# Attention, two-layer block: both weightings of a key tile side by side in TensorE's order for the first four key tiles

## Chip, cores and metric

One core of one Trainium2 chip runs the whole program. The metric is the device time of one execution in microseconds (us), as the median of several runs. Engines by the profile's names: PE is TensorE's matmul (PEld its weight loads), DVE is VectorE, ACT is ScalarE, POOL is GpSimd, SP is SyncE.

## What is computed

The reference is two layers of a mixed network (attention, a clustered dense layer, a selective scan, a small mixture of experts), each with a residual sum and layer norms. The change lies in the attention alone, which for 2 batches of 1024 tokens, 32 heads of 16 values each, is

```python
q = rotary((x @ wq).reshape(b, s, H, HD))      # likewise k; v without rotary
scores = einsum('bqhd,bkhd->bhqk', q, k) / sqrt(HD)
scores = where(causal, scores, finfo.min)
probs = softmax(scores, axis=-1)
out = einsum('bhqk,bkhd->bqhd', probs, v).reshape(b, s, d)
```

## The kernel before, in words

The 64 pairs of batch and head are taken as 8 groups of 8 heads; a group is two **quads** of 4 heads, so 16 quads follow one another. In a quad the 1024 keys are 8 tiles of 128, and the 1024 queries are two halves of 512; causality drops the pairs in which all keys are later than all queries. That leaves 12 pairs of key tile and half (`VALUE_UNITS`): tiles 0 to 3 with both halves, tiles 4 to 7 with the second half alone.

While quad Q is computed, other work for quad Q+1 goes on in between. The order of all of it is written out by hand as two strings, `FIRST` for the first quad of a group and `SECOND` for the second. Every engine walks the same string (`walk`) and does only its own part of each letter:

- **S**, a score unit (38 in a quad; lines 427, 430): PE multiplies keys by queries into one of three PSUM slots, with a second product (line 430) that adds the causal mask where needed; ACT then takes the exponential into `probs` (line 520). PE may write a slot only after the exponential of three units before.
- **M**, a maximum unit (38; lines 394, 397): PE multiplies queries by keys of the *next* quad into one of two PSUM banks; DVE then reduces it to row maxima (line 594). PE may write a bank only after the reduction of two units before.
- **P**, a projection chunk (line 361) for the next group: 16 in a `FIRST` string, 8 in a `SECOND` one. Four of them fill one bank, ACT copies it out (letter a, line 472, in `FIRST`), and the next four wait for that copy.
- letters b, d, e, f, g, h: rotary and the split into three bf16 parts on DVE, POOL and ACT, in `FIRST` alone; t, v, w: turning the values, in `SECOND` alone.
- **T**, the turning of the maxima (lines 405 and 601 to 613), which waits for all 38 reductions.
- **W**, a **weighting** unit (12; line 441): for one key tile and one half, PE multiplies the probabilities of four heads by the values, with each head in its own 32 columns of the array: 4 heads in 2 passes, 8 matmul instructions, 32 columns of weights. W0 is tile 0 with the first half, W1 tile 0 with the second half, W2 and W3 are tile 1, W4 and W5 tile 2, W6 and W7 tile 3; W8 to W11 are tiles 4 to 7. They are 512, 512, 384, 512, 256, 512, 128, 512 columns wide up to W7.

Since PE works through its queue in order, the string decides what stands between two units. A unit that waits for a PSUM bank holds up all that stand behind it. `probs` has two buffers, by odd and even tile, so the exponentials of tile j wait for the weighting of tile j-2 with the same half. After W6 and after W11, the last for a half, ACT copies that half's sums out (line 531). In the last two quads there is no next group, so P and the rotary letters do nothing, and in the last quad the maximum units fall away too. Quads 4 to 11 are a loop of two turns.

Of the kernel before, what the change touches and what calls it, by code (L numbers as in the profile page):

```python
# [73 lines left out]

FIRST = "SMMPMMPMPMSMSMPMaSSbSPMMSSdSePMMfPMPgMhWaSbSPMSMdPMePMSfPgMMhaSbWWMSPMdeSSSMPMfgPMMPhaSbSMWSSMSMdSeMfSWgWMShSSMMSWSMMMSMWTSWSSSSWSSWW"
SECOND = "SPPSSSPSPMSMvSSMSMWSMSMSSMSMSMWMMtMwSMWMSMSMSMPMMWMMSSMWMSMSSMSMPMMPMMWMMPMSMSSMSMSMWMSWTSSWvSSStSWSwWW"
PROJECT = "PPPPab" + "PPPPdaebfgh" * 3 + "PPPPdvefgh" + "twPPPPvtw"
ORDERS = (FIRST, SECOND)  # L80
NSC, NW = len(SCORE_UNITS), len(VALUE_UNITS)
# [1826 lines left out]
```

## Time and profile before

| what | value |
|---|---|
| runs shown | 2284.85, 2285.04, 2286.21 us (median 2285.04) |
| profiled execution | 2285.66 us, of which the profile's span is 2283.9 us |
| PE busy | 1931.1 us (85%), 7500 matmuls |
| DVE busy | 1692.8 us (74%) |
| ACT busy | 1169.0 us (51%) |
| L441, the weightings | 1536 matmuls, 160.0 us busy |
| L594, the maxima | 432 and 176 reductions, 271.3 and 105.9 us busy |
| L520, the exponentials | 608, 316.0 us busy |

Busy times of PE overlap inside one line, since matmuls are pipelined: the distance from one start to the next start is what a matmul costs the engine, and that is what is read from the timelines below. The span holds all stages; the attention quads lie at about 102 to 777 us from its start. Times in the rows are us from the span's start, and idle times stand in square brackets with what ended them. A row of a timeline merges neighbours of one kind, so its second number runs to the end of the last of them.

### The profile page before, as it was taken

The page shows a single profiled execution, that of the slowest core. Times are in us where ns is not written, and L with a number is a line of the kernel's source. Part 1 is how long each engine was busy: PE and PEld are TensorE (multiplying, and loading weights), DVE is VectorE, ACT ScalarE, POOL GpSimd, SP SyncE. Part 2 cuts the span into 40 slices and gives each one's busy share as a digit, 9 for nine tenths or more (in the row PEclk, how much of TensorE's full clock was granted, in tenths as well). Part 3 has the DMA queues.
Part 4 walks back from the last instruction along what each step waited for, and adds up shares of the span by engine and source line. Part 5 has one row for each costly group of instructions (what it writes and reads, how often), then busy time and mean ns, then how long its engine had stood idle before and what let it go on. Part 6 is the DMA issues. An engine that isn't in the chain of part 4 may idle for free. (4 is left out here: it accounts for less than half of the span.)

```text
span 2283.9 us, 29490 instructions
## 1 busy us (share of the span) xinstructions
PE 1931.1 (85%) x7500; PEld 815.3 (36%) x7500; DVE 1692.8 (74%) x2531; ACT 1169.0 (51%) x2435; POOL 986.3 (43%) x775
## 2 busy tenths in 40 slices
PE   5699999899999569857888888888898777758997
PEld 3244444344443135423333233333333222214543
DVE  5578678477677037574899989998999899963554
ACT  3166566565665423146677666666766654431111
POOL 1000000000000011120799989998999889961211
PEclk9799999999999779979999999999999898989999
DMA  4353253352350352022400040004000300013210
GB/s 153 70 89 77 51 89 72 58 89 52 58 94 7 72 148 67 5 73 75 181 29 28 19 181 21 26 28 176 28 28 23 152 16 9 9 48 146 86 67 28
DMA packets 89158, 155.66 MB, mean 68 GB/s; under 512 B 14703, under 2 KB 52335, under 8 KB 84288
## 3 DMA queue, kind: packets, MB, share of 16 engines
q1 hardware_dynamic: 89023, 154.08, 25.1%
q8 instruction: 59, 0.97, 0.2%
q14 instruction: 76, 0.61, 0.1%
HBM read 119.47 MB, written 34.08 MB: 67 GB/s over the span
## 5 line engine op out<-in xcount | busy, mean ns | idle before, releaser
L1383 POOL TENSOR_TENSOR hc<-hs,work 128x512 f32<-128x512 f32 x512 | 671.0, 1331 | 87.0 <-DVE hs L1483 78.8
L1161 PE MATMUL ps<-hc,identity 128*128 128x512 f32 x1024 | 549.0, 644 | 112.7 <-POOL hc L1383 103.0
L1326 ACT ACTIVATE ps<-dts,na 128x512 f32<-128x512 f32 x512 | 346.9, 684 | 208.1 <-DVE hs L1483 206.2
L520 ACT ACTIVATE probs<-ps 128x512 f32<-128x512 f32 (+1 forms) x608 | 316.0, 577 | 242.6 <-PE ps L430 148.4
L1161 PEld LDWEIGHTS ps<-hc,identity 128*128 128x128 f32 x1024 | 184.2, 198 | 459.9 <-POOL hc L1383 318.1
L1483 DVE TENSOR_TENSOR_SCAN hs<-ps,state,dbx 128x512 f32<-128x512 f32 x256 | 317.8, 1275 | 15.2 <-ACT ps L1326 11.4
L1483 DVE TENSOR_TENSOR_SCAN hs<-ps,dbx 128x512 f32<-128x512 f32 x256 | 305.0, 1212 | 13.4 <-ACT state L1282 5.6
L636 POOL TENSOR_TENSOR t_sin<-q_swap,cos_sin 128x512 f32<-128x512 f32 x32 | 41.6, 1300 | 615.1 <-DVE q_swap L557 615.1
L594 DVE TENSOR_REDUCE mx<-ps 128x1 f32<-128x512 f32 (+3 forms) x432 | 271.3, 666 | 34.5 <-PE ps L394 19.0
L394 PE MATMUL ps<-k,q 96*128 96x512 bf16 (+3 forms) x768 | 228.7, 340 | 18.6 <-DMA q<-split_parts 10.4
L1457 DVE TENSOR_TENSOR dbx<-ps,work 128x1024 f32<-128x1024 f32 x192 | 231.5, 1206 | 12.0 <-ACT ps L1277 12.0
L594 DVE TENSOR_REDUCE nm<-ps 128x1 f32<-128x384 f32 (+3 forms) x176 | 105.9, 640 | 162.1 <-PE ps L397 160.8
L427 PE MATMUL ps<-q,k 99*128 99x512 bf16 (+3 forms) x768 | 211.1, 329 | 15.9 <-DMA q<-m_parts 6.2
L361 PE MATMUL ps<-xnT,w 128*128 128x512 f32 (+1 forms) x384 | 202.7, 621 | 12.1 <-DMA w<-in_w_qkv 5.3
L441 PE MATMUL ps<-probs,va 128*32 128x512 f32 (+3 forms) x1536 | 160.0, 499 | 5.2 <-ACT probs L520 4.7
L1371 POOL TENSOR_TENSOR dbx<-u_sb,work 128x512 f32<-128x512 f32 x128 | 162.4, 1269 | 0.0
L394 PEld LDWEIGHTS ps<-k,q 96*128 96x128 bf16 x768 | 75.8, 100 | 173.6 <-DVE mx L594 90.5
L819 POOL TENSOR_TENSOR work<-x_sb,up 128x512 f32<-128x512 f32 x16 | 20.2, 1263 | 263.8 <-DVE up L853 263.8
L1653 PE MATMUL ps<-t_wo,t_y 128*128 128x512 f32 x256 | 114.3, 601 | 21.5 <-DMA t_y<-y_d 21.5
L1139 PE MATMUL ps<-scan_in,wzr 128*128 128x512 f32 x256 | 131.1, 607 | 0.0
L1125 PE MATMUL ps<-scan_in,wxr 128*128 128x512 f32 x256 | 116.9, 600 | 2.7 <-ACT scan_in L1343 2.7
L427 PEld LDWEIGHTS ps<-q,k 99*128 99x128 bf16 x768 | 73.0, 98 | 115.9 <-ACT probs L520 58.5
(178 smaller groups left out, 2410.8 us busy)
## 6 DMA issues: line engine op xcount, KB each, us to landing
work<-bc_d SPq DMA_DIRECT2D x32, 1024.0 KB, 10.3
split_parts<-parts SPq DMA_DIRECT2D x32, 384.0 KB, 5.4
k<-split_parts SPq DMA_DIRECT2D x96, 128.0 KB, 4.6
q<-split_parts SPq DMA_DIRECT2D x96, 128.0 KB, 4.4
wxr<-in_w_in SPq DMA_DIRECT2D x32, 256.0 KB, 2.7
wzr<-in_w_in SPq DMA_DIRECT2D x32, 256.0 KB, 2.6
y_d<-yo SPq DMA_DIRECT2D x32, 256.0 KB, 2.1
t_y<-y_d SPq DMA_DIRECT2D x4, 2048.0 KB, 10.0
```

What stands on the lines that cost most here:

```text
L361: mm = pe.matmul(pr_ps, w3[:, par, w, k, :], xnT[:, k, tokens(base, tb)], start=(k == 0), stop=(k == KC - 1))
L394: mm = pe.matmul(bank[:, y * w:y * w + w], q6[0:QK, head, i * P:i * P + P], k6[0:QK, head, BLK * p:BLK * p + w], start=True, stop=not diag)
L427: mm = pe.matmul(slot[:, y * w:y * w + w], k6[:, head, j * P:j * P + P], q6[:, head, hi - w:hi], start=True, stop=not diag)
L441: mm = pe.matmul(o_ps[VW * h:VW * h + VW, lo:hi], va[:, j, VW * h:VW * h + VW], probs[:, j % 2, h, lo:hi], start=(j == 0), stop=(n in COPY ...
L520: act.activation(probs[:, j % 2, h:h + heads, hi - w:hi], st_ps[u % SLOTS][:, 0:heads * w].rearrange("p (x n) -> p x n", x=heads), ACT.Exp ...
L594: dve.tensor_reduce(out, bank[:, 0:heads * w].rearrange("p (x n) -> p x n", x=heads), AX.X, ALU.max, negate=True).then_inc(a.max_rd, 1)
L1161: pe.matmul(ps[:, PY, :], keep.ident[:], hc[:, n % HC_RING, :], start=False, stop=(n == NS - 1)).then_inc(s.ys, 1)
L1326: act.activation(ps[:, PDA + DA_SLOT[n], :], dts[:, par, :], ACT.Exp, scale=col(na, m, n)).then_inc(s.da, 1)
L1371: pool.tensor_tensor(dbx[:, n % RING, :], u_sb[:], bcb[:, n, :], ALU.mult).then_inc(s.dbp, 1)
L1383: pool.tensor_tensor(hc[:, n % HC_RING, :], hs[:, n % RING, :], bcb[:, NS + n, :], ALU.mult).then_inc(s.hc, 1)
L1457: dve.tensor_tensor(dbx[:, n % RING:n % RING + 2, :], u.unsqueeze(1).broadcast_to([P, 2, BLK]), bcb[:, n:n + 2, :], ALU.mult).then_inc(s.d ...
L1483: dve.tensor_tensor_scan(hs[:, n % RING, :], ps[:, PDA + DA_SLOT[n], :], dbx[:, n % RING, :], 0.0 if zero_start else col(state, m, n), ALU ...
```

## The change

Only the two strings differ. In both, the letter of W0, W2, W4 and W6 is taken from its place and put directly in front of W1, W3, W5 and W7. W8 to W11 stay, and so does the order of all other letters among themselves.

```diff
-FIRST = "SMMPMMPMPMSMSMPMaSSbSPMMSSdSePMMfPMPgMhWaSbSPMSMdPMePMSfPgMMhaSbWWMSPMdeSSSMPMfgPMMPhaSbSMWSSMSMdSeMfSWgWMShSSMMSWSMMMSMWTSWSSSSWSSWW"
-SECOND = "SPPSSSPSPMSMvSSMSMWSMSMSSMSMSMWMMtMwSMWMSMSMSMPMMWMMSSMWMSMSSMSMPMMPMMWMMPMSMSSMSMSMWMSWTSSWvSSStSWSwWW"
+FIRST = "SMMPMMPMPMSMSMPMaSSbSPMMSSdSePMMfPMPgMhaSbSPMSMdPMePMSfPgMMhaSbWWMSPMdeSSSMPMfgPMMPhaSbSMWWSSMSMdSeMfSgWWMShSSMMSSMMMSMWWTSWSSSSWSSWW"
+SECOND = "SPPSSSPSPMSMvSSMSMSMSMSSMSMSMWWMMtMwSMMSMSMSMPMMWWMMSSMMSMSSMSMPMMPMMWWMMPMSMSSMSMSMMSWWTSSWvSSStSWSwWW"
```

In `FIRST`, W0 moves from between M14 and S9 to behind S13, where W1 and W2 stood side by side; W2 moves from there to behind M27, in front of W3; W4 had only the letter g between itself and W5, which is not PE's; W6 moves from between S28 and S29 to behind M37, in front of W7. In `SECOND`, W0 moves from behind M3 to behind M8, W2 from behind M12 to behind M18, W4 from behind M21 to behind M29, and W6 from behind M36 to behind S30. ACT's copy of the first half's sums moves with W6. The counts that PE's waits use are made from the strings by `reads_behind`, so they follow by themselves. No instruction and no DMA is added or taken away.

## Rows read from the trace of the kernel before

**Rows 1.** Windows: a FIRST and a SECOND quad, then the last two quads.
```profile
275.70:321.84 46.14, 44.91 (x294) 19.76 (x290) 36.76 (x67) 28.28 (x54) 5.07 (x4) 1.00 0.58 107
321.84:361.14 39.30, 39.10 (x281) 17.38 (x281) 24.59 (x43) 23.71 (x45) 0.00 (x0) 1.00 0.20 38
713.02:750.75 37.73, 33.07 (x261) 13.59 (x258) 24.50 (x43) 21.45 (x42) 0.00 (x0) 1.00 0.05 9
750.75:777.20 26.45, 24.14 (x180) 7.75 (x176) 0.00 (x0) 20.76 (x41) 0.00 (x0) 0.94 0.06 11
```

**Rows 2.** Timeline of PE, SECOND quad at 321.84, W0 and S12.
```profile
329.05 1.07 PE L441 MATMUL ps<-probs,va 128*32 128x512 f32 x8
330.05 0.34 PE L427 MATMUL ps<-q,k 99*128 99x384 bf16 x1
...
331.18 0.38 PE L427 MATMUL ps<-q,k 99*128 99x512 bf16 x1
331.40 0.33 PE L394 MATMUL ps<-k,q 96*128 96x384 bf16 x1
```

**Rows 3.** Timeline of PE: W4 and W5 joined, then W4 alone.
```profile
307.87 0.38 PE L427 MATMUL ps<-q,k 99*128 99x512 bf16 x1
308.18 1.50 PE L441 MATMUL ps<-probs,va 128*32 128x256 f32 x16
309.61 0.39 PE L394 MATMUL ps<-k,q 96*128 96x512 bf16 x1
...
342.88 0.64 PE L441 MATMUL ps<-probs,va 128*32 128x256 f32 x8
343.45 0.39 PE L394 MATMUL ps<-k,q 96*128 96x512 bf16 x1
```

**Rows 4.** Timeline of DVE, SECOND quad: reductions around the four moved units.
```profile
330.71 2.90 DVE L594 TENSOR_REDUCE nm<-ps 128x1 f32<-128x384 f32 x5 [0.84 <-PE ps L397]
335.50 1.28 DVE L594 TENSOR_REDUCE mx<-ps 128x1 f32<-128x512 f32 x2
337.17 2.71 DVE L594 TENSOR_REDUCE mx<-ps 128x1 f32<-128x512 f32 x4 [0.39 <-PE ps L394]
341.69 1.99 DVE L594 TENSOR_REDUCE mx<-ps 128x1 f32<-128x512 f32 x3 [0.29 <-PE ps L394]
352.82 0.68 DVE L594 TENSOR_REDUCE mx<-ps 128x1 f32<-128x512 f32 x1
```

**Rows 5.** Timeline of ACT: S9's exponential behind W0; the copy in front of P8.
```profile
330.48 0.49 ACT L520 ACTIVATE probs<-ps 128x384 f32<-128x384 f32 x1 [0.44 <-PE ps L430]
...
289.45 0.58 ACT L472 ACTIVATE q_raw<-ps 128x512 f32<-128x512 f32 x1
```

**Rows 6.** Timeline of PE: M13, M23 and M37 of the SECOND quad.
```profile
336.74 0.39 PE L394 MATMUL ps<-k,q 96*128 96x512 bf16 x1
...
343.89 0.38 PE L394 MATMUL ps<-k,q 96*128 96x512 bf16 x1
...
353.70 0.39 PE L394 MATMUL ps<-k,q 96*128 96x512 bf16 x1
```

**Rows 7.** Timelines, FIRST quad at 275.70: P8; DVE's M33, M34; M36; W7; T0.
```profile
290.71 1.07 PE L361 MATMUL ps<-xnT,w 128*128 x2
...
312.08 1.49 DVE L594 TENSOR_REDUCE mx<-ps 128x1 f32<-128x512 f32 x2
...
313.62 0.39 PE L394 MATMUL ps<-k,q 96*128 96x512 bf16 x1 [0.36 <-DVE mx L594]
...
314.60 1.06 PE L441 MATMUL ps<-probs,va 128*32 128x512 f32 x8
315.74 0.28 PE L405 MATMUL ps<-identity,nm 128*32 128x128 f32 x1
```

**Rows 8.** Timelines of DVE and ACT behind W0 in the last two quads.
```profile
725.00 3.78 DVE L594 TENSOR_REDUCE mx<-ps 128x4 f32<-128x512 f32 x6 [1.30 <-PE ps L397]
...
758.52 2.75 ACT L520 ACTIVATE probs<-ps 128x384 f32<-128x384 f32 x6 [1.80 <-PE ps L430]
```

## The prediction

> **What bounds the kernel now.** I read the windows by quad first, then the timelines of PE, DVE and ACT side by side around each moved unit. The chain of waits on the page ends in the last stage and says nothing of the attention.
>
> In a middle `FIRST` quad PE is busy 44.91 of 46.14 us, in a `SECOND` one 39.10 of 39.30 [rows 1], at a granted clock of 1.00. So PE looks like the bound, and whatever shortens PE's stream should shorten the quad. DVE is busy 36.76 and 24.59 us, ACT 28.28 and 23.71 [rows 1]: over a whole quad both have room. But the letters are not spread evenly. Within a run of S and M letters PE is held by two short queues: an M may start only when the reduction two before it is done, an S only when the exponential three before it is done. PE needs 0.22 us for a 512-wide product (331.18 to 331.40 [rows 2]); one reduction takes 0.68 us, and two in a row 1.28, so they follow one another every 0.60 [rows 4]. So where M letters stand close, DVE is slower than PE, and the units in between, the weightings among them, fill the difference. The reader should look at the idle times of DVE and ACT just behind a weighting: 0.84 us of DVE behind W0 and 0.39 behind W2 [rows 4], 0.44 of ACT behind W0 [rows 5]. There PE was the late one. Where the next product starts right after a reduction's end, DVE is late.
>
> **What a join saves.** No instruction goes. A lone 512-wide weighting holds PE 1.00 us (329.05 to 330.05 [rows 2]) and comes 0.09 late, since 307.87 to 308.18 is 0.31 [rows 3] where the same 512-wide product otherwise takes 0.22. So it costs 1.09. W4 alone, 256 wide, takes 0.57 (342.88 to 343.45 [rows 3]), with the 0.09 it is 0.66. W4 and W5 side by side take 1.43 (308.18 to 309.61 [rows 3]), with one 0.09 it is 1.52, against 1.09 + 0.66 = 1.75: a join saves 0.23 us. Put as a ledger: a moved unit leaves its old place, worth 1.09 us (W0), 0.66 (W4), and midway and beyond by the same slope 0.88 (W2) and 0.45 (W6); at its new place it takes 0.23 less: 0.86, 0.65, 0.43, 0.22.
>
> In a `SECOND` string all four units stood alone, so there are 4 new joins. In a `FIRST` one W2 was joined to W1 and W4 to W5 already, so there are 2. Over 8 groups that is 48 joins, 48 x 0.23 = 11.0 us, if PE alone sets the pace.
>
> The Trainium skill says, on the page TensorEngine Tiling (Array Packing), in its Key Properties, that a change of tiling mode drains TensorE. The trace agrees in kind: the 0.09 and the rest of the 0.23 sit at the change from full-width to 32-column products. By that rule alone the sum is the whole 11.0 us (the first rival).
>
> **What the old place gives back.** When a unit leaves, PE reaches the next letters earlier by its cost, but only as far as their banks and slots are free. The shortest distance from a reduction's end to the product that it frees is 0.05 us (312.08 + 1.49 = 313.57 to 313.62 [rows 7]). For each place I take the smallest room up to the new place. Its bounds are 0 and the full cost.
>
> `SECOND` quad:
> - W0 of 1.09. S12 uses S9's slot. S9's exponential can start earlier by ACT's idle 0.44 [rows 5] plus the 0.08 by which neighbours overlap (as two reductions take 1.28 and not 1.36); it ended at 330.97, S12 started at 331.18 [rows 2, 5], so 0.21 - 0.05 = 0.16 more. It gives 0.68. DVE's room, 0.84, is larger. Taken at the new place 0.86: **+0.18**.
> - W2 of 0.88. M13's own room is 336.74 less the end of M11's reduction (335.50 + 0.68) less 0.05 = 0.51 [rows 4, 6]; behind it M15 waits for M13's reduction, which can move by 0.39 + 0.08 = 0.47 [rows 4]. Gives 0.47, takes 0.65: **+0.18**.
> - W4 of 0.66. M23 started at 343.89 [rows 6], M21's reduction ended at 341.69 + 1.99 = 343.68 [rows 4]: gives 0.16, takes 0.43: **+0.27**.
> - W6 of 0.45. M37 started at 353.70 [rows 6], M35's reduction ended at 352.82 + 0.68 = 353.50 [rows 4]: gives 0.15, takes 0.22: **+0.07**.
>
> Together +0.70 us. It isn't made good within the quad, since behind a block DVE has run dry and starts again with PE (0.29 us idle behind W3 [rows 4]).
>
> `FIRST` quad: behind W0 the projection chunk P8 waits for ACT's copy of the bank, which ended at 289.45 + 0.58 = 290.03; P8 started at 290.71 [rows 5, 7]. It gives 0.68 - 0.05 = 0.63 of 1.09. W0 takes 0.86 in front of W1. W2 goes from one joined place to another, 0.65 each: 0. So +0.23. W6: PE already waits 0.36 for DVE at M36 [rows 7], and DVE's two reductions before take 1.49 in place of 1.28 [rows 7], so there is room for 0.21; W6 takes 0.22 in front of W7. T0 stood 315.74 - 314.60 = 1.14 behind W7's start, 0.14 more than a weighting's 1.00 [rows 2, 7], and that wait is now hidden. 0.23 - 0.21 + 0.22 - 0.14 = **+0.10**.
>
> Last two quads: in quad 14, without P and rotary, DVE sat idle 1.30 us behind W0 [rows 8], so all of 1.09 comes back; about -0.4 of the 2 x 0.23 possible. In quad 15 the exponentials set the pace, and ACT was idle 1.80 us behind W0 [rows 8]; S9 to S14 now run on without it, but the block of two behind S14 makes ACT wait later. Between 0 and -1.8; I take the middle, -1.
>
> Sum: 7 x 0.70 + 7 x 0.10 - 0.4 - 1 = **+4.2 us**. The 7 quads of a kind show the same distances. Against the profiled execution's 2285.66 us that gives 2289.9, and since the median of the runs shown lies 0.6 lower, 2289.3. A letter whose room I have not looked at can only add, so I take 2289.6. ACT's copy of half a quad's sums, which moves with W6, falls into ACT's idle time before S31 and costs nothing; the DMAs are the same and later only by these shifts.
>
> **Rivals.**
> 1. *PE alone sets the pace* and every join pays: 2285 - 11.0 = 2274. For it: PE's busy share, and a join's clean price. Against it: the small rooms at M23, M37 and S12, and M36 that waits already. It decides once the old places give back over 2.16 us a `SECOND` quad, where I find 1.46. Anything faster by over 0.2% counts here: 0.11.
> 2. *The lateness is made good*: DVE and ACT finish earlier in front of each block, and waits behind it (M36, T0) shrink by as much: about 2285, within 2 us. Against it stands DVE's idle time behind the blocks. 0.20.
> 3. *The cover is lost in full*: S and M letters chained over ACT and DVE together leave no room, and the old places give nothing: `SECOND` +2.16, `FIRST` 0.86 + 0.22 - 0.14 = +0.94, over 8 groups +24.8: 2310. Idle of 0.84 and 0.44 behind W0 speaks against all of it; a part, over +8 us, has 0.10. To it belongs the clock: over the last quad, where PE waits for ACT, the granted clock is 0.94 against 1.00 before [rows 1], some stretch at the half level; more waits could bring that into the middle quads.
>
> The Trainium skill's page TensorE: Matmul & The Clock Gate (Part 1) says that an idle TensorE falls to half clock. The trace agrees for the last quad; the waits that I expect, at most 0.43 us in one place, are near the 0.36 that a full-clock quad holds already.
>
> **How the numbers follow.** My forecast, a loss of 2 to 8 us (2287 to 2293), has 0.59. A measurement of this kernel can tell about 0.2%, 4.6 us, from no change, so slower means over 2289.6 us, which cuts the forecast in two. Slower: 0.35 of the forecast and the 0.10 of rival 3, 0.45. Same: 0.24 and 0.20, 0.44. Faster: 0.11. The range 2282 to 2296 leaves out rival 1 and the far part of rival 3.
>
> **What the profile after would show.** Rows of 16 weightings where rows of 8 stood, W0 and W1 holding PE for 1.8 to 1.9 us together. DVE's 0.84 and 0.39 behind M3 and M12 gone or small, PE's starts at M8, M23 and M37 right behind a reduction's end; a `SECOND` quad of about 40.0 us, a `FIRST` one of about 46.2. If `SECOND` quads come out under 39 us, the room was larger than I read, and the forecast is wrong. If they exceed 41, a wait that I have not seen sits in front of a block.

## The result, and the profile after

| | median of the runs | lowest to highest | profiled execution |
|---|---|---|---|
| before | 2284.94 us (6 runs) | 2284.69 to 2288.62 | 2285.66 us |
| after | 2295.44 us (6 runs) | 2287.69 to 2297.70 | 2287.69 us |

The changed kernel takes 1.0038 times as long (95% interval 1.0022 to 1.0054). That is 10.5 us by the medians, but the execution whose trace was kept was the quickest of its six and lost 2.0 us. A second set of seven runs (the first experiment) gave 2292.93; all 13 runs of the changed kernel have a median of 2293.31, about 8 us over before. So two things have to be explained: the trace, and the few us by which the medians exceed it.

The windows of a `FIRST` and a `SECOND` quad and of the last two, for the kernel after. Columns: stretch, length, then busy time and instructions of PE, PEld, DVE, ACT and POOL, granted PE clock, DMA share, GB/s. They answer to [rows 1].
```profile
277.52:323.75 46.23, 44.78 (x294) 19.96 (x290) 36.53 (x67) 28.16 (x54) 5.07 (x4) 1.00 0.55 111
323.75:363.75 40.00, 39.16 (x285) 17.82 (x282) 24.32 (x43) 23.47 (x45) 0.00 (x0) 1.00 0.16 31
717.42:754.77 37.35, 32.85 (x261) 13.73 (x258) 24.45 (x43) 21.56 (x42) 0.00 (x0) 1.00 0.05 9
754.77:781.95 27.18, 24.68 (x180) 8.15 (x176) 0.00 (x0) 20.61 (x41) 0.00 (x0) 0.87 0.06 11
```
The `SECOND` quad is 0.70 us longer at a full clock, the `FIRST` one 0.09, quad 14 is 0.38 shorter, quad 15 is 0.73 longer. PE's busy time in the `SECOND` quad hardly moved (39.10 to 39.16), so nearly all that was added shows as idle time of PE. The busy time can't show what the joins save: a 512-wide product is recorded with 0.39 us, but in a row it costs 0.22, so a product that stands alone counts for more.

The timeline of PE in that `SECOND` quad, the four joined blocks and the product behind each.
```profile
334.04 1.92 PE L441 MATMUL ps<-probs,va 128*32 128x512 f32 x16
335.90 0.39 PE L394 MATMUL ps<-k,q 96*128 96x512 bf16 x1
...
338.32 0.39 PE L394 MATMUL ps<-k,q 96*128 96x512 bf16 x1 [0.21 <-DVE mx L594]
...
341.86 1.71 PE L441 MATMUL ps<-probs,va 128*32 128x384 f32 x16
343.50 0.50 PE L394 MATMUL ps<-k,q 96*128 96x512 bf16 x2
...
350.34 1.50 PE L441 MATMUL ps<-probs,va 128*32 128x256 f32 x16
351.77 0.60 PE L394 MATMUL ps<-k,q 96*128 96x512 bf16 x2
...
356.08 0.39 PE L394 MATMUL ps<-k,q 96*128 96x512 bf16 x1 [0.15 <-DVE mx L594]
...
356.74 1.28 PE L441 MATMUL ps<-probs,va 128*32 128x128 f32 x16
357.95 0.28 PE L405 MATMUL ps<-identity,nm 128*32 128x128 f32 x1
```
W0 and W1 hold PE for 335.90 - 334.04 = 1.86 us, where one alone took 1.00 and came 0.09 late [rows 2, 3]: the joins do save PE time. But the two products with an idle time in brackets wait for a reduction, and W6 with W7 now starts right behind such a wait.

The timeline of DVE in the same quad, its reductions around the blocks. It answers to [rows 4].
```profile
333.05 1.79 DVE L594 TENSOR_REDUCE nm<-ps 128x1 f32<-128x384 f32 x3 [0.21 <-PE ps L397]
336.38 1.29 DVE L594 TENSOR_REDUCE nm<-ps 128x1 f32<-128x512 f32 x2 [1.54 <-PE ps L397]
337.59 3.90 DVE L594 TENSOR_REDUCE mx<-ps 128x1 f32<-128x512 f32 x6
...
343.93 3.18 DVE L594 TENSOR_REDUCE mx<-ps 128x1 f32<-128x512 f32 x5 [0.93 <-PE ps L394]
...
352.19 5.06 DVE L594 TENSOR_REDUCE mx<-ps 128x1 f32<-128x512 f32 x8 [0.95 <-PE ps L394]
```
Before, DVE stood idle 0.84 and 0.39 us behind W0 and W2 [rows 4]. The first is down to 0.21 and the second is gone, and behind the blocks there are gaps of 1.54, 0.93 and 0.95. DVE's idle time was not used up, it was gathered in longer pieces: between the first and the last reduction of the quad, the pieces over 0.15 us add up to 4.66 us, against 3.75 before. Between two of the long ones up to eight reductions follow one another at DVE's own pace, and PE goes at that pace. It can be counted: an M or S unit is held when its product starts less than 0.08 us behind the end of the reduction or exponential that frees its bank or slot. In this quad 20 units are held, against 12 before.

Counted over the whole attention (first matmul of a quad to that of the next; each entry is after less before):

| | trace after | trace of the second set |
|---|---|---|
| 7 `SECOND` quads | +5.17 us | +4.71 |
| 7 `FIRST` quads | -1.07 | +0.68 |
| quad 14 | -0.38 | -0.38 |
| quad 15 | +0.73 | +0.20 |
| attention | **+4.45** | **+5.21** |
| start of the attention | +0.30 | +1.44 |
| all that follows the attention | -2.73 | +1.01 |
| execution | +2.02 | +7.65 |

Against this one trace of before, the attention lost about the same in both, 4.5 to 5.2 us. Of the 5.6 us between the two executions 4.9 lie ahead of it and behind it. Quads 0, 7 and 8, at the start and at the border between the loop's two turns, vary by 1 to 2.4 us from execution to execution: quad 8, 50.95 us before, was 49.77 after and 50.93 in the second set. Quads 0 and 8 give -1.55 of the -1.07; the other five `FIRST` quads add +0.48, between -0.2 and +0.3 each.

These lengths hold waits that come and go from trace to trace. Away from the loop's border, it is 0.36 us in most places from the end of a quad's last weighting to the first product of the next quad, and up to 1.6 in some. In the trace before it was 0.57 behind quad 10 and 0.83 behind quad 12. Behind quad 12 that product waits for a DMA; from the timeline of PE:
```profile
673.66 0.39 PE L427 MATMUL ps<-q,k 99*128 99x512 bf16 x1 [0.40 <-DMA q<-m_parts]
```
If a quad is counted only up to the start of its last weighting W11 (and a `FIRST` quad from M14, behind which the first unit is moved), these waits stay out. Then both traces agree quad by quad: a `SECOND` quad is 0.81 us longer in quads 1, 3 and 13 and 0.70 in quads 5, 7, 9 and 11, 5.2 us together; a `FIRST` quad is 0.19 to 0.28 longer, 1.6 us together. The delay's trace below has the attention's strings of before; with it in the place of before, the same sums come out.

### The profile page after: what moved, and what is told of

The parts are those of the page before. It is cut to its first block and busy times, and to the rows that moved or that the text cites. A ratio compares the mean times of both kernels' runs of the same rounds, so it can differ in the third digit from the quotient of the medians.

```text
span 2285.9 us, 29490 instructions
## 1 busy us (share of the span) xinstructions
PE 1921.9 (84%) x7500; PEld 815.4 (36%) x7500; DVE 1688.7 (74%) x2531; ACT 1166.1 (51%) x2435; POOL 986.2 (43%) x775
## 5 line engine op out<-in xcount | busy, mean ns | idle before, releaser
L441 PE MATMUL ps<-probs,va 128*32 128x512 f32 (+3 forms) x1536 | 150.3, 497 | 5.2 <-ACT probs L520 4.7
```

## The experiments

**The changed kernel again.** No edit; it asks which part of the first set's 10 us is the kernel's.

> The changed kernel once more, for another execution's trace. Its first profile puts the end of the last weighting at 782.0 us where before had 777.2, a loss of 4.8 us in attention, yet the median of its runs is 10.5 us above before and the runs lie 10 us apart. Theory A (attention is fixed, the stages behind it vary with when they start): attention ends again at 781.5 to 782.5 us, the total lies anywhere from 2287 to 2298 us and the difference from the first profile is all behind 782 us. Rival B (attention itself varies, for instance by a clock that falls in its middle quads): attention ends 5 to 10 us later in a slower execution, with middle quads over 40.5 or 47 us.

Measured: 2292.93 us (2289.68 to 2295.41), ratio 1.0035 (1.0024 to 1.0046), against 2285.63 for 30 runs of the kernel before (2281.67 to 2289.62). The windows of a `FIRST` and a `SECOND` quad and of the last one:
```profile
279.17:325.39 46.22, 44.77 (x293) 19.96 (x290) 36.52 (x67) 28.18 (x54) 5.07 (x4) 1.00 0.60 108
325.39:365.38 39.99, 39.15 (x285) 17.83 (x281) 24.31 (x43) 23.46 (x45) 0.00 (x0) 1.00 0.18 31
757.20:783.85 26.65, 23.72 (x180) 7.95 (x176) 0.00 (x0) 20.56 (x41) 0.00 (x0) 0.94 0.06 11
```
The two middle quads repeat to 0.01 us, so the rival that middle quads are longer in the slower executions falls. The attention ended at 783.85, later than the 782.5 that I expected at most, of which 1.1 us over the trace after is its later start. The loss is real, and 10.5 us was the high end of it.

**The `SECOND` string alone, and the `FIRST` string alone.**
```diff
-SECOND = "SPPSSSPSPMSMvSSMSMWSMSMSSMSMSMWMMtMwSMWMSMSMSMPMMWMMSSMWMSMSSMSMPMMPMMWMMPMSMSSMSMSMWMSWTSSWvSSStSWSwWW"
+SECOND = "SPPSSSPSPMSMvSSMSMSMSMSSMSMSMWWMMtMwSMMSMSMSMPMMWWMMSSMMSMSSMSMPMMPMMWWMMPMSMSSMSMSMMSWWTSSWvSSStSWSwWW"
```

> Only the SECOND string changed, FIRST as before. Theory (the old places give back less than the new ones take, by the room of DVE and ACT): SECOND quads 40.0 to 40.2 us where before has 39.3 to 39.4, FIRST quads 46.0 to 46.2 as before; the last weighting ends 5 to 6.5 us later than before's 777.2 us. Rival (the lateness passes from quad to quad and the two strings act together): SECOND quads within 0.3 us of before and FIRST ones longer. Total by theory A of the later stages: anywhere from 2287 to 2298 us.

In the other kernel only the `FIRST` line is replaced, as in the change.

> Only the FIRST string changed, SECOND as before. Theory: FIRST quads 46.2 to 46.3 us, 0.2 above before's 46.0 to 46.1, SECOND quads 39.3 to 39.4 as before. Rival (the lateness of one string passes into the other): SECOND quads over 39.6 us.

Measured: `SECOND` alone 2291.69 us (2286.95 to 2294.61), ratio 1.0027 (1.0018 to 1.0036); `FIRST` alone, one execution, 2284.54. Windows of a `FIRST` and a `SECOND` quad, first with `SECOND` alone changed:
```profile
192.14:238.18 46.04, 44.80 (x294) 19.79 (x290) 36.66 (x67) 28.32 (x54) 5.07 (x4) 1.00 0.56 107
...
325.54:365.55 40.01, 39.16 (x282) 17.82 (x282) 24.32 (x43) 22.51 (x44) 0.00 (x0) 1.00 0.15 26
```
then with `FIRST` alone changed:
```profile
275.10:321.32 46.22, 44.77 (x293) 19.95 (x290) 36.53 (x67) 28.16 (x54) 5.06 (x4) 1.00 0.58 109
321.32:360.63 39.31, 39.11 (x286) 17.37 (x282) 24.60 (x43) 23.72 (x45) 0.00 (x0) 1.00 0.20 31
```
The two parts don't act on each other: 40.01 with an untouched `FIRST`, 46.22 with an untouched `SECOND`. Counted up to W11 as above, each string costs the same alone as in the changed kernel, so the `SECOND` string carries about three quarters of the loss of these quads (5.2 of 6.8 us). With `SECOND` alone the attention ended at 784.14, 6.9 us later than before and not 5 to 6.5: 1.0 us of it is a longer wait behind quad 4, which has the letters of before.

**A pure delay behind the attention.** In the kernel before, ten copies on DVE follow one another between the attention and the next stage, each waiting for the one before.
```diff
-        clear(nc, (*a, *c, *n))
+        pad = ctx.enter_context(nc.semaphore("ac_pad"))
...
+                for k, tile in enumerate((t_cos, t_sin, q_rot, q_rest, vT, q_swap, t_cos, t_sin, q_rot, q_rest)):
+                    if k:
+                        dve.wait_ge(pad, k)
+                    dve.tensor_copy(tile[:], q_raw[:]).then_inc(pad, 1)
+        clear(nc, (*a, *c, *n, pad))
```

> The kernel before with all orders unchanged, but with ten 512-wide copies on DVE, one waiting for the other, between the attention and the next stage: a pure delay, some 4 to 7 us by the length of such operations (0.35 to 0.7 us each). Theory A (the later stages' time depends on when they start): the total differs from before by clearly more or less than the delay seen at the first matmul of the next stage, and runs lie further apart than before's 4 us. Rival C (what the runs of the changed kernel show beyond 5 us comes from the new order): total is before plus the delay, within 1.5 us, and the runs lie close together.

Measured: 2287.10 us (2281.31 to 2294.91), ratio 1.0011 (0.9999 to 1.0022). From the last weighting to the next stage's first matmul it took 37.39 us, against 31.83 before: the delay that arrived is 5.6 us. The first and the last copy, from the timeline of DVE:
```profile
778.15 0.43 DVE L652 COPY t_cos<-q_raw 128x512 f32<-128x512 f32 x1 [34.56 <-PEq L273]
...
782.30 0.43 DVE L652 COPY q_rest<-q_raw 128x512 f32<-128x512 f32 x1
```
Only 1.5 us of it is in the medians, with an interval of -0.2 to +5.0 that just leaves out the 5.6; the runs lie 13.6 us apart, those of before 8.0. From that first matmul to the end eight traces need between 1471.2 and 1477.8 us (1474.84 before, 1471.18 after, 1475.93 in the second set, 1471.9 here). So the later stages vary by some 3 us either way. But so does the attention: here, with the strings of before, it took 670.97 us, 3.8 less than in the trace before, 1.3 of it in quad 15 and 1.5 in quads 7 and 8. Where the rest of the delay went isn't shown, then. What is shown is that a difference of 3 to 4 us between two single traces says nothing by itself.

**The opposite change.** The W letters alone are moved to places where, in the trace of before, DVE or ACT was the late one; `FIRST` gets one block more, `SECOND` keeps its eleven.
```diff
-FIRST = "SMMPMMPMPMSMSMPMaSSbSPMMSSdSePMMfPMPgMhWaSbSPMSMdPMePMSfPgMMhaSbWWMSPMdeSSSMPMfgPMMPhaSbSMWSSMSMdSeMfSWgWMShSSMMSWSMMMSMWTSWSSSSWSSWW"
+FIRST = "SMMPMMPMPMSMSMPMaSSbSPMMSSdSePMMfPMPgMhWaSbSPMSMdPMePMSfPgMMhaSbWWMSPMdeSSSMPMfgPMMPhaSbSMWSSMSMdSeMWfSgMSWhSSMWMSSMMMSMWTSSSWSSSWSWW"
-SECOND = "SPPSSSPSPMSMvSSMSMWSMSMSSMSMSMWMMtMwSMWMSMSMSMPMMWMMSSMWMSMSSMSMPMMPMMWMMPMSMSSMSMSMWMSWTSSWvSSStSWSwWW"
+SECOND = "SPPSSSPSPMSMvSSMSMSMSMSSMSMSWMMWMtMwSMWMSMSMSMPMMWMMSSMWMSMSSMSMPMMPMMWMMPMSMSSMSMSMWMSWTSSWvSSStSWSwWW"
```

> The opposite of the change: the orders of all other letters as before, but W units put where DVE or ACT is late, more of them alone and some joined where both queues are full (found by replaying the two strings with the durations of the traces). Theory (a weighting is worth most where a product would otherwise wait for a reduction or an exponential): FIRST quads 45.2 to 45.5 us, SECOND 39.2 to 39.4, attention 5.5 to 7.5 us shorter than before; the total is lower than before by that, give or take what the later stages do. Rival (only the number of changes between full-width and 32-column products counts, 0.23 us each): it has 10 blocks of weightings in FIRST against 9 before, and 10 in SECOND against 11, so attention would be within 1 us of before.

Measured: 2283.08 us (2280.43 to 2289.26), ratio 0.9995 (0.9985 to 1.0005). Windows of a `FIRST` and a `SECOND` quad:
```profile
190.84:236.03 45.19, 44.67 (x293) 19.66 (x290) 36.62 (x67) 28.33 (x54) 5.07 (x4) 1.00 0.55 108
...
321.05:360.34 39.29, 39.05 (x281) 17.29 (x282) 24.75 (x43) 23.12 (x45) 0.00 (x0) 1.00 0.20 35
```
The middle `FIRST` quads are shorter by 0.81 to 0.84 us up to W11, most of it behind T, and the `SECOND` ones are as before. The attention took 669.65 us in place of 674.73, less than the 5.5 to 7.5 that I expected, and only 1.3 less than the 670.97 of the trace with the delay. The interval of the total (-3.4 to +1.1 us) doesn't tell a gain from no change. By the quads, a `FIRST` string gains from the places of its units with one change of mode more, not fewer. (The expectation counts 10 blocks in `SECOND`; its string has 11, as before.)

**Lighter DVE and ACT, with either order.** In both orders the maxima and the exponentials go over half of each unit's columns; the other half of the probabilities stays at 1.0, set once by an added `memset`. That part of the softmax is left out.
```diff
-dve.tensor_reduce(out, bank[:, 0:heads * w].rearrange("p (x n) -> p x n", x=heads),
+dve.tensor_reduce(out, bank[:, 0:heads * w].rearrange("p (x n) -> p x n", x=heads)[:, :, 0:w // 2],
...
-act.activation(probs[:, j % 2, h:h + heads, hi - w:hi],
+act.activation(probs[:, j % 2, h:h + heads, hi - w:hi - w // 2],
```

> The kernel before with DVE's maxima over only the first half of each bank's columns and ACT's exponentials over only the first half of theirs (the other half of the probabilities stays at 1.0), so that DVE and ACT are done sooner and PE does the same products: its quads serve as the base for the next run. Expected about 44.4 us a FIRST and 38.0 a SECOND quad, since most of PE's waits fall away.

> The changed kernel with the same two halvings. Theory (joining weightings saves 0.23 us each, and the room of DVE and ACT at the old places eats it): with more room the sign turns, SECOND quads 0.1 to 0.9 us shorter than in the run before this one, where at full width they are 0.7 to 0.8 us longer; FIRST quads 0 to 0.4 us shorter, where at full width they are 0.2 longer. Rival (the longer blocks themselves cost, for instance by PE's own handling of sixteen 32-column products): SECOND quads stay 0.7 to 0.8 us longer.

Measured, one execution each: 2270.35 us with the order of before, 2265.82 with the order of after. A `FIRST` and a `SECOND` quad, order of before:
```profile
193.89:238.38 44.49, 44.14 (x294) 19.85 (x290) 28.35 (x67) 21.44 (x54) 5.06 (x4) 1.00 0.61 109
238.38:276.58 38.20, 38.20 (x286) 17.77 (x282) 16.29 (x43) 16.93 (x45) 0.00 (x0) 1.00 0.19 31
```
and order of after:
```profile
191.23:235.69 44.46, 44.09 (x293) 20.00 (x289) 28.21 (x67) 21.36 (x54) 5.07 (x4) 1.00 0.59 107
235.69:273.60 37.91, 37.74 (x286) 18.10 (x282) 16.18 (x43) 16.91 (x45) 0.00 (x0) 1.00 0.20 32
```
The same move that costs a `SECOND` quad 0.70 us gains it 0.29 when DVE and ACT need less for each unit. The weightings and their blocks are the same in both, so the loss isn't in the blocks: it is the reductions and exponentials around them. Unit by unit, W0's old place now gives back 1.08 us, nearly all of 1.09, and behind the block of W0 and W1 the quad is 0.22 ahead, the whole worth of one join. The places of W2, W4 and W6 give back 0.63 of 0.88, 0.43 of 0.66 and 0.33 of 0.45, so the gain stays under the 4 x 0.23 = 0.92 that PE saves. In these middle `SECOND` quads no unit or one is held with the order of before, 4 or 5 with that of after. A `FIRST` quad gains 0.00 to 0.02 up to W11, where at full width it loses 0.19 to 0.28.

**Both at once.** S, M, P and W letters of both strings were put in a new order, found by replaying the strings with the durations of the traces: M and S letters are spread to DVE's and ACT's pace, and the weightings stand in 7 blocks (`FIRST`) and 6 (`SECOND`).
```diff
+FIRST = "MMPMMPPMMPMSMSMaSSbMSPSMSSPdeMfPMSgMPSSMShWabWMMdePPMSfPMSgMPhSaMbSSWMSdMSPSeSSMfPMgPMhPMWabMSMSSMSdMeWMfSSMgSMhWWSMSSMSMSSMWWSTSSWW"
+SECOND = "MMPPMMPMSMSMSSMMSSPvMSSMSMStMwSMSWWSMSMSSMSMSMSSMWWMMSPSMMPMSMSSMWWMSMSSMPMMPMSSSMMWWSMSSMSMWWTvSSStwWW"
```

> A version meant to beat both: S, M, P and W letters of both strings reordered together (the other letters keep their own order), so that M and S letters come no faster than DVE and ACT serve them and joined weightings stand where both queues are full; found by replaying the strings with the durations of the traces. Theory (DVE's and ACT's pace between the blocks decides, joins pay where it allows): FIRST quads 41.5 to 43.5 us, SECOND 38 to 40, some 80.5 to 82 us a pair against 85.4 before, attention 25 to 33 us shorter and the total 2252 to 2261 us. Rival (PE is bound by its products, so that order can win no more than the waits of 1.2 to 2.6 us a quad): attention at best 15 us shorter.

Measured: 2257.37 us (2256.12 to 2258.50), ratio 0.9875 (0.9859 to 0.9892), ahead of both kernels. The windows of a `FIRST` and a `SECOND` quad:
```profile
264.88:308.50 43.62, 43.36 (x294) 20.35 (x290) 37.03 (x67) 28.00 (x54) 5.07 (x4) 1.00 0.63 116
308.50:345.76 37.26, 37.11 (x285) 18.43 (x281) 25.11 (x43) 23.33 (x45) 0.00 (x0) 1.00 0.17 31
```
The timeline of PE in that `SECOND` quad, W0 with W1:
```profile
319.62 1.93 PE L441 MATMUL ps<-probs,va 128*32 128x512 f32 x16
```
The timeline of DVE, reductions behind that block and behind a later one:
```profile
322.12 3.87 DVE L594 TENSOR_REDUCE mx<-ps 128x1 f32<-128x512 f32 x6 [1.77 <-PE ps L394]
...
329.24 3.19 DVE L594 TENSOR_REDUCE mx<-ps 128x1 f32<-128x512 f32 x5 [0.56 <-PE ps L394]
```
The attention took 647.4 us, 27.3 less. This `FIRST` quad is a little over the expected 41.5 to 43.5, and the `SECOND` one below 38 to 40. The same block of W0 and W1 leaves DVE idle 1.77 us here, longer than in the changed kernel, and six reductions follow one another behind it here too. But in the whole quad only 5 units are held, against 20: most letters stand far enough apart for DVE and ACT to keep up. So joined blocks and a short quad go together where the order around the blocks allows it. How much of the 27.3 us the joins bring isn't shown, since no run has this order without them.

## Why the prediction was right, and where its sizes were off

**The cause held, the size less so.** The first set's median, 2295.44, lies outside my 2287 to 2293 and 0.6 us inside the end of the range; the second set's, 2292.93, lies in both. I forecast that each join pays its 0.23 us on PE and that the old places give back less than the units' cost, because DVE and ACT are late there. Unit by unit in the `SECOND` quad (start after the quad's first matmul, after less before), the ledger ran as written. By it the line should stand at +0.18 behind W0 and W1, -0.29 behind W2 left (0.18 - 0.47), +0.36 behind W2 and W3, and +0.70 at the end.

| unit | forecast | measured | what stands before it |
|---|---|---|---|
| M8 | -0.68 | -0.68 | W0 has left |
| M9 | +0.18 | +0.18 | W0 and W1 joined |
| M15 | -0.29 | -0.31 | W2 has left |
| M19 | +0.36 | +0.33 | W2 and W3 joined |
| M23 | +0.20 | +0.17 | W4 has left |
| M30 | +0.63 | +0.61 | W4 and W5 joined |
| M37 | +0.48 | +0.48 | W6 has left |
| T0, end | +0.70 | +0.69, +0.70 | W6 and W7 joined |

No step is off by over 0.03 us. S12, which I had named as the limit behind W0's old place, is held in the changed kernel, and so are M15, M23 and M37. The rooms, read as the distance from a reduction's end to the product that it frees, were the right measure, and the light kernels show the mechanism by taking it away.

**The Trainium skill**, page TensorEngine Tiling (Array Packing), Key Properties, says that a change of tiling mode drains TensorE. The traces agree that such a change costs PE time: the whole worth of a join, 0.22 us, arrives behind W0 and W1 in the light kernel, while at full width the quad was 0.70 longer all the same.

**Sizes that were off.** The forecast of the attention, +4.2, looks near the +4.45 and +5.21 of two traces, but that is luck: the trace of before, which both are held against, has long waits of its own. The parts, counted up to W11, are others:
- `SECOND`: 0.70 in quads 5, 7, 9 and 11, of which I had taken one, and 0.81 in 1, 3 and 13, where the old places of W0 and W2 give back some 0.06 less each: +5.2 for my +4.9. "The 7 quads of a kind show the same distances" was read from one quad of them.
- `FIRST`: +0.19 to +0.28 a quad for my +0.10, +1.6 in all for my +0.7. W0's old place gave back 0.57 and not 0.63, W6's 0.17 and not 0.21, and of W6's 0.22 at the new place only 0.06 to 0.15 was hidden in T0's wait. The five quads' whole lengths, +0.48 / 5 = +0.10, agree with my figure only because of the waits behind quads 10 and 12 before.
- Quad 14: -0.38 for -0.4.
- Quad 15: I took -1, "between 0 and -1.8", and it cost +0.73 and +0.20 against the trace of before, more against others. This is the step that failed, and its sign was wrong.

My -1 rested on ACT's idle 1.80 us behind W0 [rows 8], and that row held more than the block. The clock had fallen there, and W0 held PE for 757.82 - 755.95 = 1.87 us, where it takes 1.00 [rows 2]. From the timeline of PE before:
```profile
755.95 1.94 PE L441 MATMUL ps<-probs,va 128*32 128x512 f32 x8
757.82 0.50 PE L427 MATMUL ps<-q,k 99*128 99x384 bf16 x1
```
Two other traces have the letters of before in quad 15, with the delay (25.13 us) and with `FIRST` alone (25.12), both at a granted clock of 1.00. There ACT was idle 0.50 us behind W0, so 0.50 was about what the place could give at full clock (without W0, S14 starts 0.5 us earlier); from the timeline of ACT in the trace with the delay:
```profile
754.72 2.73 ACT L520 ACTIVATE probs<-ps 128x384 f32<-128x384 f32 x6 [0.50 <-PE ps L430]
```
With the letters of after it took 27.18, 26.65 and, with `SECOND` alone, 26.78, each time with a stretch at the half level. So the change costs quad 15 between 0.2 and 2.1 us, by the trace that it is held against.

The exponentials did run on without W0: S0 to S14 in one row of 15. What I had not priced is the new place: the block of two behind S14, and the clock that it meets. The windows of quad 15 after, up to the block and over it:
```profile
754.77:758.00 3.23, 1.88 (x14) 0.68 (x10) 0.00 (x0) 3.09 (x6) 0.00 (x0) 1.00 0.41 70
758.00:762.66 4.66, 4.61 (x14) 1.16 (x15) 0.00 (x0) 4.66 (x11) 0.00 (x0) 0.52 0.06 11
762.66:765.65 2.99, 2.99 (x17) 0.60 (x17) 0.00 (x0) 0.89 (x2) 0.00 (x0) 0.61 0.02 5
```
The timeline of ACT in quad 15 after, the exponentials ahead of the block and behind it:
```profile
756.35 7.20 ACT L520 ACTIVATE probs<-ps 128x512 f32<-128x512 f32 x15
766.14 2.07 ACT L520 ACTIVATE probs<-ps 128x512 f32<-128x512 f32 x4 [2.59 <-PE ps L427]
```
The timeline of PE there, the block of W0 and W1 and the product behind it:
```profile
762.66 3.06 PE L441 MATMUL ps<-probs,va 128*32 128x512 f32 x16
765.65 0.50 PE L427 MATMUL ps<-q,k 99*128 99x512 bf16 x2
```
PE first waited for ACT (busy 1.88 of 3.23 us at clock 1.00); then most of the next stretch was granted at the half level, 1.2 of 2.4 GHz (mean 0.52), which cost little, since ACT was the late one (S14 starts 0.04 us later than in the second set, where the clock fell later); and the block, which now came at once instead of half of it earlier, fell into the rest of that stretch at a mean of 0.61. It took 2.99 us in place of 1.86 (2.50 and 2.69 in the other two traces), and ACT stood idle 2.59 behind it. Without that excess of 0.6 to 1.1 us the three quads would be about 26.0 us long, which is an estimate, since no trace has them at full clock. That is still 0.9 over 25.1: the block of two itself keeps ACT waiting. I had said that it would, but let it take back at most what the old place gave.

The Trainium skill, page TensorE: Matmul & The Clock Gate (Part 1), says that an idle TensorE falls to half clock. The traces agree in part: behind the same waits of PE (busy 1.88 of the first 3.23 us) the clock fell in the trace after and stayed full in the one with the delay. My part of rival 3 on the clock, that this could spread to the middle quads, did not come with the change: their granted clock is 1.00, but for the border between the loop's turns, where it falls before too. In the trace with both strings reordered it fell once, in quad 13, which took 38.87 us where the others away from the border took 37.1 to 37.5:
```profile
642.68:681.55 38.87, 38.87 (x282) 18.83 (x282) 25.05 (x43) 21.54 (x43) 0.00 (x0) 0.96 0.18 29
```

**The rivals.** The first (PE alone, 2274) fell by the `SECOND` quads, 40.00 and not 38.4; it holds in part only with the lighter maxima and exponentials. The second (made good, 2285) fell by T0, which is as late as the end. The third, as a loss in full, fell by the rooms measured: in the ledger above the four old places give back 1.46 us, as I had read them. That the first set's median is over +8 us doesn't speak for it.

**What stays open.** Counted up to W11 the change costs 5.2 + 1.6 - 0.4 = 6.4 us in quads 0 to 14, and with quad 15's 0.2 to 2.1 it is 6.6 to 8.5: one and a half times to twice my +4.2, and about the 7.3 us of the second set and the 8 us of all 13 runs. So no loss outside the attention is needed to explain the medians; the first set's 10.5 stays over it. Against the trace with the delay the attention lost 8.2 and 9.0 us, so the 4.5 to 5.2 are the low end. Not found is why the waits at the quads' ends, the clock of quad 15 and the stages behind the attention (-2.7 and +1.0 in two traces) differ from execution to execution.

## What to carry to other kernels

Before gathering work of one kind to save its change of mode, look at who waits behind the old place: a block that stands where another engine is late costs little, and when it leaves only the room there comes back. Price the new place too, with its clock and with what the engines behind it will have in their queues. Read both from more than one trace: here one execution's clock and one wait for a DMA were as large as the terms of the sum. Set the pace of the letters around the blocks first (M and S to DVE and ACT), and join then: together that gave 1.25%, while the join alone lost 0.35%.

## What the runs showed of the hardware that was not expected

- The clock's fall in the last quad is not the same in each execution. Nor does a like wait always bring it: in the trace with the added delay, whose attention is that of before, quad 15 starts in the same way, and its clock stays full:
```profile
748.24:773.37 25.13, 22.65 (x180) 7.49 (x176) 0.00 (x0) 20.74 (x41) 0.00 (x0) 1.00 0.07 12
```
  That is 1.3 us less than the 26.45 of before [rows 1] for the same letters, so this one quad by itself varies by more than most terms of the sum.
- Inside a quad, away from the waits at its ends, the same letters take the same time in every trace: up to W11 the change costs a `SECOND` quad 0.68 to 0.71 us (quads 5, 7, 9 and 11) or 0.80 to 0.82 (1, 3 and 13), whichever two traces of the two orders are compared.
- A chain of ten copies that held the next stage back by 5.6 us cost 1.5 us in the median of 12 runs (interval of the ratio 0.9999 to 1.0022); in its one trace the attention ahead of it was 3.8 us shorter than in the trace of before.
